# An adaLN block with attention and a sorted expert layer: places worked out behind the statistics, the second normalising ahead of the returned rows' copies, the last maximum between the shared products

## The chip, the cores and the metric

One NeuronCore of a Trainium2 chip runs the whole program in one launch. The metric is device time in microseconds (us). The engines are TensorE (PE, with its weight loads shown as PEld), VectorE (DVE), ScalarE (ACT), GpSimd (POOL) and SyncE (SP, which only issues transfers). They run on their own and wait for each other on semaphores.

## The reference

Eight batches of 512 rows with 256 columns go through a causal attention without a query projection, and then through a layer of 32 experts of which each row uses 6. Cut to what matters:

```python
h = layernorm(x) * (1 + ca) + sa                 # ca, sa, ga, cb, sb, gb: per batch, from c @ wmod
kv = h @ W.T;  K, V = kv[..., :256], kv[..., 256:]
x = x + ga * (h + softmax(causal(h @ K.T)) @ V)
h = layernorm(x) * (1 + cb) + sb
scores = sigmoid(h @ gate.T)                     # 32 experts
top 4 of 8 groups, then top 6 experts; their scores normalised, times 2.5
routed = sum over the 6 experts of weight * (silu(h @ g.T) * (h @ u.T)) @ dn.T
shared = (silu(h @ sg.T) * (h @ su.T)) @ sdn.T
out = x + gb * (routed + shared)
```

## The kernel before

The program has two stages. In the attention stage each batch is held as four tiles of 128 rows. In the block stage rows that lie sorted by expert in DRAM are worked through in 224 blocks of 128. The change lies in the attention stage.

`run_batches` calls one function, `attention(b, m, p, late, more)`, for b = 0 to 7 on each engine: 0 and 1 written out, 2 to 5 as a loop of two iterations with two calls, 6 and 7 written out. Each engine has its own body of `attention` (PE at L734, ACT at L988, DVE at L1359, POOL at L570), and the order of the instructions in these bodies is the order in which the engine works. Nothing else plans it. `late` is true from b = 1, and it means that the call also carries routing work of batch b - 1; `more` is true up to b = 6, and it means that the call also carries the start of batch b + 1.

What one late call does, engine by engine and in order, as far as it is spoken of later:

- PE: the shared expert's products of batch b - 1 (L688) in two halves; `turn(i)` transposes the probabilities of tile i (L740) and waits for the exponentials; `score(b, i)` ends with L731; `attend(i)` multiplies by V (L753); `rank_of` (L709 to L714) counts rows by expert and waits until DVE has both halves of the shared hidden values; then the transposes of the next batch's normalised tiles (L612), `share_out` (L695), the next batch's keys (L642), `back_h` (L669), `score(b + 1, 0)` and `score(b + 1, 1)` (L729, L731), the transposes of this batch's second normalising (L802, eight of them, each waiting for its tile), the next batch's values (L652), the router's logits (L812) and `back_rows` (L669).
- ACT: the exponentials (L994), tanh for the shared expert (L986), copies of the turned probabilities (L1002), `normal_front` (L919), copies of the keys (L959, L968), `return_h` (L946: two copies of the attention input, back in row form, from PSUM), `normal_rows` (L919 again: this batch's second normalising, waiting for the statistics), the modulated copies of it (L959), the values (L973), the router's exponential (L1030) and `return_rows` (L954), which waits until all rows of batch b - 2 have been scattered, for they lay in the same buffer.
- DVE: `choose_groups` and `choose_experts` (L1164 to L1204) with the first half of `share` inside; `row_max(b, 2)` (L1362); `output(0)` (L1373 to L1378); `share(b - 1, 1)` (L1248, then L1251 which reads what L1248 wrote); `row_max(b, 3)`; `output(1)`; `read_ranks` (L1210, L1211); `place` (L1225 to L1240: from the choice of experts to the row's place in the sorted order; its last instruction raises `pos_ready`); `sum_ahead` (L1138); `output(2)`, `output(3)` and the statistics (L1101 to L1132); `gate_share` (L1260); `row_max(b + 1, 0)` and `row_max(b + 1, 1)`; `add_share` (L1269).
- POOL: `scatter` (L562), one indirect transfer for each of 4 tiles x 6 experts: 24 a batch, in order, the first behind `pos_ready`.

At the end of call 6 DVE also works out the first table of blocks (L1279 to L1334), and at the end of call 7 PE goes over to the block stage (L849 to L893), whose results POOL scatters again (L591).

Of the kernel before, what the change touches and what calls it, by code (L numbers as in the profile page):

```python
# [27 lines left out]
def build_adaln_block(nc, x, wT, gateT, bias, guT, dnT, sguT, sdnT, cT, wmod, out):  # L28
    B, S, D = x.shape
# [32 lines left out]
    with ExitStack() as ctx:  # L62
        def sb(name, shape, dt=F32):
            return ctx.enter_context(nc.sbuf_tensor(name, shape, dt))
# [58 lines left out]
        late = sb("late", [P, 2 * NT * ROW + KI * S])  # L123
# [478 lines left out]
        def _(pe):  # L602
# [131 lines left out]
            def attention(b, m, p, late, more):  # L734
                def turn(i):


                    pe.wait_ge(probs_ready, NT * b + i + 1)
                    for j in range(i + 1):
                        last = nc.tensor.transpose(turned_in(i)[:, P * j:P * (j + 1)], probs[i % 2][:, P * j:P * (j + 1)],  # L740
                                                   ident[:])
                    last.then_inc(probs_turned, 1)

                def attend(i):
                    pe.wait_ge(pT_ready, NT * b + i + 1)
                    if i == 0:
                        pe.wait_ge(V_ready, 2 * b + 2)
                        if late:
                            pe.wait_ge(esig_ready, b)
                    elif i < NT - 1:  # L750
                        pe.wait_ge(o_scaled, NT * b + i)
                    for j in range(i + 1):
                        last = mm(attended_in(i)[:, 0:D], pT_s[i % 2][:, P * j:P * (j + 1)], V[:, j, :], start=(j == 0),  # L753
                                  stop=(j == i))
                    last.then_inc(attended, 1)
# [18 lines left out]
                turn(1)  # L774
                score(b, 3)
                attend(1)
                if late:
                    pe.wait_ge(share_hidden, KI * b)
                    rank_of(b - 1, bank[2][:, 0:NT * E], bank[3][:, 0:E])
                turn(2)  # L780
                turn(3)
                attend(2)
                attend(3)
                if more:
# [125 lines left out]
        def _(act):  # L910
# [23 lines left out]
            def normal_rows(b, p, m):  # L934

                act.wait_ge(stats_ready, b + 3)
                apart(act)
                normal(b, 0, norm2_normal)

            def return_h(b, p):  # L940

                if not (isinstance(b, int) and b < 2):
                    act.wait_ge(o_scaled, NT * (b - 1))
                for c, n in enumerate((6, 7)):
                    act.wait_ge(h_returned, 2 * b + c + 1)
                    copy(h[p][:, 2 * c:2 * c + 2, :].rearrange("p a d -> p (a d)"), bank[n][:]).then_inc(h_ready, 1)  # L946
# [14 lines left out]
            def copy_keys(b):  # L961
                for k in range(KD):
                    act.wait_ge(h_turned, KD * b + k + 1)
                    apart(act)
                    modulate(hT[:, k, :], bank[k][:], b, k, CA, SA).then_inc(hT_ready, 1)
                for c in range(KD):
                    act.wait_ge(kt_mm, KD * b + c + 1)
                    copy(KT[:, c, :], bank[c][:]).then_inc(KT_ready, 1)  # L968
# [19 lines left out]
            def attention(b, m, p, late, more):  # L988
                def exps(i):
                    keys = P * (i + 1)  # L990
                    act.wait_ge(max_ready, NT * b + i + 1)
                    if i >= 2:
                        act.wait_ge(probs_turned, NT * b + i - 1)
                    a(probs[i % 2][:, 0:keys], bank[4 + i % 2][:, 0:keys], ACT.Exp, bias=negmax[:, i:i + 1],  # L994
                      accum_out=rowsum[:, i:i + 1]).then_inc(probs_ready, 1)

                def copy_turned(i):

                    act.wait_ge(probs_turned, NT * b + i + 1)
                    if i >= 2:  # L1000
                        act.wait_ge(attended, NT * b + i - 1)
                    copy(pT_s[i % 2][:, 0:P * (i + 1)], turned_in(i)[:, 0:P * (i + 1)]).then_inc(pT_ready, 1)  # L1002

                exps(0)
                exps(1)
                if late:
                    share(b - 1, 0)
                copy_turned(0)
                exps(2)
                if late:  # L1010
                    share(b - 1, 1)
                copy_turned(1)
                exps(3)
                copy_turned(2)
                copy_turned(3)
                if more:
                    normal_front(b + 1, 1 - p)
                    copy_keys(b + 1)
                    return_h(b + 1, 1 - p)
                normal_rows(b, p, m)  # L1020
                if isinstance(b, int) and b == 0:
                    act.wait_ge(modT_ready, 2)
                for k in range(KD):
                    act.wait_ge(h2_turned, KD * b + k + 1)
                    apart(act)
                    modulate(h2T[:, k, :], bank[k][:], b, k, CB, SB).then_inc(h2T_ready, 1)
                if more:
                    copy_values(b + 1)
                act.wait_ge(logits_mm, b + 1)
                a(esig[:].rearrange("p t e -> p (t e)"), bank[7][:, 0:NT * E], ACT.Exp, scale=-1.0  # L1030
                  ).then_inc(esig_ready, 1)
                return_rows(b, p, m)
# [53 lines left out]
        def _(dve):  # L1086
# [152 lines left out]
                v.tensor_scalar(dest0[:], dest0[:], float(S * TOP_K), None, ALU.add)  # L1239
                v.tensor_scalar(pos[p][:], p8[:, :, 0:TOP_K], -1.0, None, ALU.add).then_inc(pos_ready, 1)  # L1240

            def share(b, c, to=2):

                dve.wait_ge(tanh_ready, KI * b + c + 1)
                if c == 0 and not (isinstance(b, int) and b == 0):
                    dve.wait_ge(share_added, b)
                    apart(dve)
                v.scalar_tensor_tensor(out=th[:], in0=th[:], scalar=1.0, in1=bank[to][:], op0=ALU.add, op1=ALU.mult  # L1248
                                       ).then_inc(share_steps, 1)
                dve.wait_ge(share_steps, KI * b + c + 1)  # L1250
                v.scalar_tensor_tensor(out=sh[:, c, :], in0=th[:], scalar=0.5, in1=bank[to + 1][:], op0=ALU.mult,  # L1251
                                       op1=ALU.mult).then_inc(share_hidden, 1)
# [106 lines left out]
            def attention(b, m, p, late, more):  # L1359
# [29 lines left out]
                    apart(dve)  # L1389
                output(0)  # L1390
                if late:
                    share(b - 1, 1)
                row_max(b, 3)
                output(1)
                if late:
                    read_ranks(b - 1, bank[2][:, 0:NT * E], bank[3][:, 0:E])
                    place(b - 1, 1 - p)
                if not (isinstance(b, int) and (b == 0 or b >= B - 2)):
                    sum_ahead(b + 2)
                output(2)  # L1400
# [21 lines left out]
                if more:  # L1422
                    row_max(b + 1, 0)
                    row_max(b + 1, 1)
                if not more:
                    take_table(1, bank[6], range(1), 0, FULL)
                if late:
# [211 lines left out]
```

## Time and profile before

| | us |
|---|---|
| median of 3 runs (739.69 to 742.54) | 740.56 |
| the profiled execution's own time | 737.66 |
| its span, first to last instruction | 735.9 |
| PE busy in the span | 674.3 |
| DVE busy in the span | 415.8 |
| ACT busy in the span | 377.2 |
| POOL busy in the span | 422.0 |

The span is divided by the profile into stretches, and the engines' busy times are averages over stages with different limits. Times in the views count from the span's start. In a timeline a row is a run of like instructions: its start, the time until the end of the last, the line and the operation, how many, and in brackets the time the engine was idle before it and what ended that. The ends of matmuls are modelled, so one row of PE may begin a little before the row above has ended.

### The profile page before, as it was taken

What the parts mean: (1) busy time and instruction counts of PE and PEld (TensorE: products, weight loads), DVE (VectorE), ACT (ScalarE), POOL (GpSimd) and SP (SyncE); (2) the same over time, 40 slices, a digit from 0 to 9 for tenths busy, and PEclk for the clock granted to TensorE, in tenths of its full rate; (3) what the DMA queues carried; (4) which work ended last, traced back from release to release, by engine and by line L of the source; (5) the groups of instructions that cost most, each with busy time, mean ns of one, the idle gap of its engine ahead of it and who ended that gap; (6) DMA issues with size and microseconds to landing.
All of it is one profiled execution on the core that took longest, in us unless ns stands there. A gap on an engine that the chain in (4) does not pass through costs nothing.

```text
span 735.9 us, 18618 instructions
## 1 busy us (share of the span) xinstructions
PE 674.3 (92%) x3390; PEld 525.8 (71%) x3391; DVE 415.8 (56%) x1489; ACT 377.2 (51%) x1179; POOL 422.0 (57%) x437
## 2 busy tenths in 40 slices
PE   5999999999999998699999999999998999989964
PEld 3665766566656665478778888888887877878844
DVE  5358686868686888655622222333345655646573
ACT  2454444444434342255566666666665656646630
POOL 1000757575757575766767777656656656646660
PEclk9999999999999999699999999999999999999987
DMA  5896223232323232956677777565588798777846
GB/s 175 282 352 218 111 94 119 86 120 85 118 85 120 92 121 93 344 167 200 208 237 253 233 240 224 165 188 176 172 301 299 261 311 287 272 233 254 280 177 229
DMA packets 85199, 146.82 MB, mean 200 GB/s; under 512 B 13827, under 2 KB 67485, under 8 KB 84896
## 3 DMA queue, kind: packets, MB, share of 16 engines
q1 hardware_dynamic: 60576, 87.02, 37.3%
q0 software_dynamic: 19968, 55.09, 20.2%
q10 hardware_dynamic: 4608, 4.20, 1.7%
q8 instruction: 15, 0.25, 0.1%
q14 instruction: 32, 0.26, 0.1%
HBM read 81.85 MB, written 68.59 MB: 204 GB/s over the span
## 4 chain that ended last, share of the span: by engine, by line
PE 44%; DVE 21%; DMA 11%; issue 9%; ACT 3%; SPq 2%; DVEq 1%; POOL 1%; POOLq 1%; ACTq 0%
PE bank L860 16%; PE bank L893 7%; DMA hT<-sorted_dram 6%; PE bank L849 4%; PE bank L688 4%; DMA y_dram<-h,place 4%; PE bank L652 3%; PE bank L872 2%; PE bank L812 2%; DVE dn_s L1374 2%; ACT dn_s L919 2%; DVE dn_s L1377 1%; DVE th L1248 1%; PE bank L904 1%; DVE st L1101 1%
## 5 line engine op out<-in xcount | busy, mean ns | idle before, releaser
L591 POOL DMA_INDIRECT y_dram<-h,place x224 | 229.2, 1023 | 133.1 <-issue 69.0
L562 POOL DMA_INDIRECT sorted_dram<-late,pos x192 | 189.5, 987 | 160.5 <-issue 124.5
L860 PE MATMUL bank<-gu_s,V 128*128 x896 | 234.4, 384 | 0.7 <-ACT V L1044 0.7
L860 PEld LDWEIGHTS bank<-gu_s,V 128*128 128x128 f32 x896 | 153.3, 191 | 14.9 <-issue 1.5
L893 PE MATMUL bank<-dn_s,h2T 128*128 x448 | 133.9, 381 | 0.2 <-ACT h2T L1056 0.2
L1064 ACT COPY h<-bank 128x256 f32<-128x256 f32 x224 | 83.6, 373 | 76.1 <-PE bank L893 58.4
L1050 ACT ACTIVATE h2T<-bank 128x128 f32<-128x128 f32 x224 | 62.9, 281 | 61.9 <-PE bank L860 61.3
L893 PEld LDWEIGHTS bank<-dn_s,h2T 128*128 128x128 f32 x448 | 85.2, 191 | 12.3 <-issue 0.8
L1044 ACT COPY V<-bank 128x256 f32<-128x256 f32 x224 | 84.7, 379 | 10.9 <-PE bank L849 10.9
L1056 ACT COPY h2T<-bank 128x128 f32<-128x128 f32 x224 | 63.8, 285 | 1.0 <-PE bank L872 0.5
L872 PE MATMUL bank<-ident,h2T 128*128 128x128 f32 x224 | 62.1, 277 | 2.3 <-DVE h2T L1474 2.3
L1474 DVE SCALAR_TENSOR_TENSOR h2T<-h2T,KT,bank 128x128 f32<-128x128 f32 x84 | 29.2, 347 | 57.3 <-ACT h2T L1050 49.8
L688 PE MATMUL bank<-h2T,shared 128*128 128x512 f32 x128 | 59.0, 606 | 2.7 <-DVE late L1251 2.7
L1474 DVE SCALAR_TENSOR_TENSOR h2T<-h2T,hT,bank 128x128 f32<-128x128 f32 x84 | 29.1, 347 | 37.7 <-ACT h2T L1050 27.8
L919 ACT ACTIVATE dn_s<-xs,shift,rs_y 128x256 f32<-128x256 f32 (+1 forms) x64 | 33.2, 590 | 24.3 <-DVE shift L1132 24.3
L688 PEld LDWEIGHTS bank<-h2T,shared 128*128 128x128 f32 x128 | 23.6, 194 | 29.5 <-issue 24.0
L994 ACT ACTIVATE dn_s<-bank,negmax 128x128 f32<-128x128 f32 (+3 forms) x32 | 16.9, 534 | 53.2 <-DVE negmax L1362 50.9
L849 PE MATMUL bank<-ident,hT 128*128 128x128 f32 x168 | 33.0, 279 | 11.0 <-DMA hT<-sorted_dram 10.9
L729 PE MATMUL bank<-KT,hT 128*128 128x128 f32 (+3 forms) x128 | 39.9, 441 | 0.0
L849 PEld LDWEIGHTS bank<-ident,hT 128*128 128x128 f32 x168 | 22.6, 141 | 23.5 <-DMA hT<-sorted_dram 14.6
L753 PE MATMUL bank<-V,dn_s 128*128 128x256 f32 x160 | 39.4, 385 | 0.0
L872 PEld LDWEIGHTS bank<-ident,h2T 128*128 128x128 f32 x224 | 31.6, 141 | 5.7 <-DVE h2T L1474 4.6
(187 smaller groups left out, 958.6 us busy)
## 6 DMA issues: line engine op xcount, KB each, us to landing
hT<-sorted_dram SPq DMA_DIRECT2D x84, 152.0 KB
KT<-sorted_dram SPq DMA_DIRECT2D x84, 152.0 KB
late<-y_dram SPq DMA_DIRECT2D x14, 768.0 KB
gu_s<-guT SPq DMA_DIRECT2D x2, 4096.0 KB, 28.1
shared<-y_dram SPq DMA_DIRECT2D x7, 768.0 KB
ga_all<-y_dram SPq DMA_DIRECT2D x7, 768.0 KB
sorted_dram<-pad SPq DMA_DIRECT2D x33, 152.0 KB
V<-sorted_dram SPq DMA_DIRECT2D x28, 152.0 KB
```

The source lines that it names most:

```text
L562: g.indirect_dma_start(out=sorted_dram[:, :], out_offset=bass.IndirectOffsetOnAxis(ap=pos[p][:, t, j:j + 1].bitcast(U32), axis=0), in_=row ...
L591: g.indirect_dma_start(out=y_dram[:, :], out_offset=bass.IndirectOffsetOnAxis(ap=dest[n][:, 0:1].bitcast(U32), axis=0), in_=yb[n], in_offs ...
L688: last = mm(bank[to + n][:], sgu_s[:, k, SI * n + P * c:SI * n + P * (c + 1)], h2T[:, k, :], start=(k == 0), stop=(k == KD - 1))
L849: last = nc.tensor.transpose(bank[n % 2][:, P * k:P * (k + 1)], xg[n][:, P * k:P * (k + 1)], ident[:])
L860: last = mm(bank[2 + n % 2][:, 0:2 * I], xgT[n % 2][:, P * k:P * (k + 1)], gu_s[:, k, bass.ds(e, 1), :].rearrange("p a n -> p (a n)"), sta ...
L872: nc.tensor.transpose(bank[4 + n % 2][:, 0:P], hs[n % 2], ident[:]).then_inc(hs_turned, 1)
L893: mm(bank[6 + n % 2][:, 0:D], hsT[n % 2], dn_s[:, bass.ds(e, 1), :].rearrange("p a n -> p (a n)"), start=True, stop=True).then_inc(y_mm, 1)
L1044: copy(xgT[n % 2], bank[n % 2][:, 0:D]).then_inc(xgT_ready, 1)
L1050: a(sg[n % 2], bank[2 + n % 2][:, 0:I], ACT.Silu).then_inc(silu_ready, 1)
L1056: copy(hsT[n % 2], bank[4 + n % 2][:, 0:P]).then_inc(hsT_ready, 1)
L1064: copy(yb[n], bank[6 + n % 2][:, 0:D]).then_inc(y_ready, 1)
L1474: v.scalar_tensor_tensor(out=hs[n % 2], in0=sg[n % 2], scalar=xg[n][:, bass.ds(WEIGHT + e, 1)], in1=bank[2 + n % 2][:, I:2 * I], op0=ALU.m ...
```

## The change

On PE, `turn(2)` and `turn(3)` come ahead of `rank_of`. On ACT, `normal_rows` comes ahead of `return_h`. On DVE, `share` can take a function that is called between its two instructions, and `row_max(b, 3)` is put there in late calls. On DVE, `place(b - 1)` comes behind `row_max(b + 1, 1)` in calls 1 to 5, and stays behind `read_ranks` in calls 6 and 7.

```diff
@@ PE, attention
                 attend(1)
+                turn(2)
+                turn(3)
                 if late:
                     pe.wait_ge(share_hidden, KI * b)
                     rank_of(b - 1, bank[2][:, 0:NT * E], bank[3][:, 0:E])
-                turn(2)
-                turn(3)
                 attend(2)
@@ ACT, attention
                     copy_keys(b + 1)
+                normal_rows(b, p, m)
+                if more:
                     return_h(b + 1, 1 - p)
-                normal_rows(b, p, m)
@@ DVE, share
-            def share(b, c, to=2):
+            def share(b, c, to=2, between=None):
...
                                        ).then_inc(share_steps, 1)
+                if between:
+                    between()
                 dve.wait_ge(share_steps, KI * b + c + 1)
@@ DVE, attention
                 output(0)
                 if late:
-                    share(b - 1, 1)
-                row_max(b, 3)
+                    share(b - 1, 1, between=lambda: row_max(b, 3))
+                else:
+                    row_max(b, 3)
                 output(1)
+
+                soon = isinstance(b, int) and b >= B - 2
                 if late:
                     read_ranks(b - 1, bank[2][:, 0:NT * E], bank[3][:, 0:E])
-                    place(b - 1, 1 - p)
+                    if soon:
+                        place(b - 1, 1 - p)
...
                 if more:
                     row_max(b + 1, 0)
                     row_max(b + 1, 1)
+                if late and not soon:
+                    place(b - 1, 1 - p)
                 if not more:
                     take_table(1, bank[6], range(1), 0, FULL)
                 if late:
```

## Rows read from the trace of the kernel before

**Rows 1.** Busy time by stretch: call 4, from values to values; PEclk is the clock.
```profile
158.02:194.63 36.61, 34.34 (x163) 23.41 (x163) 26.88 (x99) 16.34 (x35) 23.81 (x25) 1.00 0.28 103
```

**Rows 2.** The chain that ended last, in call 4: start, us, what.
```profile
178.88 0.15 DVE routing L1225
```

**Rows 3.** Timeline of DVE, second half of call 4 and the next choice.
```profile
178.56 0.18 DVE L1211 TENSOR_TENSOR hist<-hist,bank 128x32 f32 x1
...
181.64 0.17 DVE L1240 TENSOR_SCALAR pos<-p 128x24 int32<-128x24 f32 x1
181.72 1.40 DVE L1138 BATCH_NORM_STATS2 st<-xs 128x6 f32 x4
...
191.61 0.23 DVE L1132 SCALAR_TENSOR_TENSOR shift<-mv,rs_y 128x8 f32<-128x8 f32 x1
...
200.14 0.23 DVE L1164 TENSOR_SCALAR esig<-esig 128x128 f32<-128x128 f32 x1 [5.37 <-ACT esig L1030]
```

**Rows 4.** Timeline of ACT, second half of call 4.
```profile
189.16 0.58 ACT L968 COPY KT<-bank 128x512 f32<-128x512 f32 x1 [1.13 <-PE bank L642]
189.66 1.07 ACT L946 COPY h<-bank 128x512 f32<-128x512 f32 x2
192.06 2.08 ACT L919 ACTIVATE dn_s<-xs,shift,rs_y 128x256 f32 x4 [1.32 <-DVE shift L1132]
```

**Rows 5.** Timeline of PE, call 4, from the third and fourth turn on.
```profile
177.69 0.66 PE L740 MATMUL bank<-ident,dn_s 128*128 128x128 f32 x4 [0.61 <-ACT dn_s L994]
...
181.20 1.04 PE L612 MATMUL bank<-ident,dn_s 128*128 128x128 f32 x8
...
191.33 0.22 PE L731 MATMUL bank<-causal,ident_bf 128*128 128x128 bf16 x1
192.71 1.92 PE L802 MATMUL bank<-ident,dn_s 128*128 128x128 f32 x8 [1.17 <-ACT dn_s L919]
194.47 3.62 PE L652 MATMUL bank<-dn_s,hT 128*128 128x256 f32 x16
```

**Rows 6.** Timelines of DVE, PE and ACT round the last maximum of call 4.
```profile
174.82 0.68 DVE L1248 SCALAR_TENSOR_TENSOR th<-th,bank 128x512 f32<-128x512 f32 x1
...
176.14 0.68 DVE L1362 TENSOR_REDUCE negmax<-bank 128x1 f32<-128x512 f32 x1
...
175.26 0.22 PE L731 MATMUL bank<-causal,ident_bf 128*128 128x128 bf16 x1
...
176.85 0.69 ACT L994 ACTIVATE dn_s<-bank,negmax 128x512 f32<-128x512 f32 x1 [2.24 <-DVE negmax L1362]
```

**Rows 7.** Timeline of PE: the second normalising's transposes in calls 1 and 2.
```profile
82.94 1.91 PE L802 MATMUL bank<-ident,dn_s 128*128 128x128 f32 x8 [0.82 <-ACT dn_s L919]
...
119.38 1.92 PE L802 MATMUL bank<-ident,dn_s 128*128 128x128 f32 x8 [1.14 <-ACT dn_s L919]
```

**Rows 8.** Timeline of POOL: first scatters of two batches, a longer one, first of blocks.
```profile
182.79 0.96 POOL L562 DMA_INDIRECT sorted_dram<-late,pos  x1 [5.78 <-DVE pos L1240]
...
194.16 1.43 POOL L562 DMA_INDIRECT sorted_dram<-late,pos  x1 [0.30 <-issue]
...
219.62 0.96 POOL L562 DMA_INDIRECT sorted_dram<-late,pos  x1 [6.20 <-DVE pos L1240]
...
323.68 1.00 POOL L591 DMA_INDIRECT y_dram<-h,place  x1 [1.52 <-DVE place L1465]
```

**Rows 9.** Timeline of ACT: `return_rows` at the end of call 5.
```profile
237.11 1.07 ACT L954 COPY late<-bank 128x512 f32<-128x512 f32 x2 [0.25 <-PE bank L669]
```

**Rows 10.** DVE beside `add_share`, and at the end of call 6.
```profile
193.49 1.27 DVE L1269 TENSOR_TENSOR xs<-xs,late 128x512 f32 x2
...
264.73 0.42 DVE L1362 TENSOR_REDUCE negmax<-bank 128x1 f32<-128x256 f32 x1 [0.43 <-PE bank L731]
```

**Rows 11.** Call 7: the last score on PE, the last maximum on DVE.
```profile
284.20 0.22 PE L731 MATMUL bank<-causal,ident_bf 128*128 128x128 bf16 x1
...
284.69 0.68 DVE L1362 TENSOR_REDUCE negmax<-bank 128x1 f32<-128x512 f32 x1
```

## The prediction

> **What bounds the kernel now.** I read three views in this order. First the busy time by stretch, one call of `attention` at a time, from values to values [rows 1]: call 4 takes 36.61 us, PE is busy for 34.34 of them at the full clock (granted 1.00, the 2.4 GHz level), DVE for 26.88, ACT for 16.34, POOL for 23.81. PE is nearly full, so whatever DVE loses can give at most what PE spends waiting, and the question of this change is how long PE waits in a call and for whom. Second the chain of waits: in the second half of the call it runs along DVE, with `place` in it [rows 2], through both outputs and the statistics, and from there to ACT's second normalising and PE's transposes of it. Third the timelines, which show how close the others are behind: ACT waits 1.32 us for the statistics [rows 4], PE then 1.17 us for ACT [rows 5].
>
> PE's waiting in call 4 has three parts, and one of them doesn't show as idle. (a) `turn(3)` starts 0.61 us late, behind the last exponential [rows 5]. (b) The transposes L802 start at 192.71, where the instruction ahead, L731, began at 191.33 [rows 5]; between 1.17 us (the idle shown, from a modelled end) and 1.38 (start to start) are lost, and I take 1.33, nearer to the starts. (c) These eight transposes take 192.71 to 194.47, 1.76 us, because they follow ACT's tiles one by one; eight like them from tiles that lie ready take 181.20 to about 182.07 (1.04 with the modelled end, which is about 0.17 too long), 0.87 us [rows 5]. So 0.89 us of waiting counts as busy. Together 2.83 us a call, 0.3 more than `place` on DVE costs.
>
> **`place` behind the statistics (calls 1 to 5).** Its instructions lie between the end of L1211 at 178.56 + 0.18 = 178.74 and the start of L1138 at 181.72 [rows 3]. Instructions that don't chain overlap by about 0.08 (L1240 ends at 181.81, L1138 begins at 181.72), so L1138 moves to 178.66: 3.06 us off DVE's chain. The statistics ended at 191.61 + 0.23 = 191.84 and will end at 188.78 [rows 3]. What is late next: ACT isn't free before the second copy of the keys ends at 189.74 [rows 4]. The statistics are no longer the last, ACT's queue is.
>
> Its new place costs nothing while DVE's pause covers it: DVE waits 5.37 us for the router's exponential at the end of the call [rows 3]. The call gets shorter, which moves that exponential towards `place`. Worked out on the new times: `row_max(b + 1, 1)` follows PE's last score and ends near 191.6, `place` runs to 194.6, `add_share` (1.27 [rows 10]) to 195.9, and the exponential comes at 200.14 - 2.6 = 197.5. Cover left: 1.6 us; without it `place` would push the whole next call by what is missing. Nothing on PE or ACT waits for what is queued behind it, `add_share`, before the next choice.
>
> What `place` releases is POOL. `pos_ready` comes at about 194.6 instead of 181.8, 12.8 us later. A batch's 24 scatters take from 182.79 to 219.62 - 6.20 = 213.42, that is 30.63 us, 1.27 for each with its gap [rows 8]. A call of 34.0 us still holds them; POOL's pause of 6.20 shrinks to about 3.4. The one who waits for the scatters' end is ACT's `return_rows` a call later, at 237.11 before [rows 9], 231.9 after (two calls shorter by 2.6). The scatters end at 194.6 + 1.0 + 30.6 = 226.2. 5.7 us are left for the landing; no landing row stands here, and the bound from rows is that the whole transfer must end within 5.7 us of an issue that itself took 0.96. I take no wait.
>
> **Second normalising ahead of `return_h`.** Without it ACT would copy from 189.66 for 1.07 us [rows 4] before it turned to the statistics, and tiles would come until about 192.4. With it they start when the keys are copied. Four tiles take 2.08 us [rows 4]. `return_h` follows; its copies are wanted by PE only ahead of the logits, 3.45 us of values later, and the modulated copies that now queue behind it slip by about 0.4 us against the same cover. Costed at nothing; if that cover were gone, 0.4 us a call.
>
> **Last maximum between the products, turns ahead of the ranks.** In call 4 L1248 ends at 175.50 and the score it needs at 175.48, with L1362 at 176.14 behind the second product [rows 6]. Put between, it can start at 175.55, 0.59 earlier; the exponential follows from 176.85 to 176.26, and `turn(3)` from 177.69 to 177.10 [rows 5, 6]. `rank_of`, 0.26 us of PE time that stood ahead of both turns, now stands behind `turn(3)`, after L1251, which ends 0.6 later than before, at 176.84. PE resumes its products at 177.80 instead of 178.18: 0.38 gained of the 0.61. DVE's own sum is unchanged within 0.1: two instructions change places. The rank counts are there at 177.9, ahead of DVE's `read_ranks` at 178.4.
>
> In the written-out calls DVE is ahead of PE at this point, and there the moved maximum has to wait. In call 7 the score ends at 284.20 + 0.22 = 284.42; L1362 stood at 284.69 [rows 11] and moves only to 284.49, 0.2 earlier where call 4's moves 0.59; the 0.4 between them, less 0.1 for an overlap, is what the second product and `output(1)` slip: 0.3. That is a wait the change adds; queued behind it are the second product and everything of DVE, and call 7's chain is DVE's.
>
> **The sum for one call.** On the new times of call 4: everything of PE behind `turn(3)` is 0.38 earlier, so keys are copied at 189.36 and normalised tiles come from 189.3 to 191.4. PE is through with the scores for L802 at 191.38 - 0.38 = 191.00 and wants the fourth tile at 191.66, when it is there. Eight transposes in 0.87: the values start at 191.87 instead of 194.47 [rows 5]. **2.60 us**, with 0.28 us to spare on the last tile and 0.5 on the statistics. A call is then 34.0 us.
>
> **All calls.** Calls 3 and 5 run the same code as 4: 2.6 each. Call 2 also, but its L802 waited 1.14 rather than 1.17 [rows 7] and DVE stood a little further ahead at the maximum: 2.4. Call 1 is written out, L802 waited 0.82 [rows 7], and the moved maximum gains nothing: 0.82 + 0.16 (modelled end) + 0.87 = 1.85. Sum 1.85 + 2.4 + 3 x 2.6 = 12.05. Call 6 keeps `place`; DVE's work runs through without a pause up to the first table, except 0.43 us for PE's score [rows 10], so between 0.4 lost and 0.4 gained, 0 taken. Call 7: 0.3 lost, bounds 0 and 0.6. Call 0 has no `place` and no ranks: 0. Total **12.0 us less** up to the block stage.
>
> **The block stage** starts 12 us earlier and should keep its length. One thing doesn't come along whole. Batch 4's scatters start late and batch 5's place comes early (call 6), so POOL has two batches without a pause. Call 5's `pos_ready` comes near 194.6 + 36.8 - 9.45 = 222.0 (one batch on by the first scatters of [rows 8], less what calls 1 to 4 gain); with 1.0 to the first issue, 24 scatters run to 253.6, 24 more to 284.2, 24 of batch 6 to 314.8. Before, POOL began the block stage's scatters at 323.68 after waiting 1.52 [rows 8], so it was free at 322.16: it will be free 7.4 us earlier, while the block stage asks 12 earlier, at 323.7 - 12 = 311.7. POOL starts 3.1 behind. Pauses in the first blocks and eight buffers for results can absorb that; I take 0, with 12.0 - 7.4 = 4.6 as the other end.
>
> Against the profiled execution, 737.66 (span 735.9): 725.7. The median is 2.9 above that execution, so 740.56 - 12.0 = **728.6**, own range 727 to 730.5.
>
> **A rule that speaks against the move.** One scatter of call 4 took 1.43 instead of 0.96 [rows 8], at 194.16, in the middle of `add_share` from 193.49, a DVE instruction with two inputs in SBUF [rows 10]. The Trainium skill (GPSIMD Engine Reference, Specifications) says that POOL shares its SBUF interfaces with DVE instructions that have two SBUF inputs, and the row agrees. By that rule scatters that meet other DVE work than before could stretch too, which is the last rival.
>
> **Rivals.**
> - *The tiles still pace PE* (0.15). If DVE or ACT comes half a microsecond later than worked out, (c) stays: the spare time on the tiles is only 0.28. Then 0.87 x 5 = 4.4 less gain: 733.0. For it: the small margin; against: each of the two has its own 0.5.
> - *POOL's lag goes into the blocks* (0.08). The gain ends at POOL's own 7.4 us: 733.2.
> - *PE gets still denser* (0.07): the rest of (a) and the wait for the first product go too, 0.3 us in five calls: 727 or less, to 725.5.
> - *Nothing comes out* (0.07): the block stage waits for transfers and gives all back, 738 to 742.
> - *POOL becomes the bound, slower* (0.03). ACT can't write a row buffer before its scatters end. If one scatter with its gap took 1.43 + 0.30 = 1.73 throughout, a call would take 24 x 1.73 = 41.5 instead of 36.6, five calls 24 more: 765. It decides from 36.6 / 24 = 1.53 a scatter. Against it: today's scatters already run through 30.6 of 36.6 us of DVE's work at 1.27, and only that one stretched.
>
> **How the numbers follow.** The forecast has 0.60. The range holds it, denser PE, paced tiles and the lag: 725.5 to 735. A measurement of this kernel can tell about 0.5%, 3.7 us, from no change; faster by more holds 0.60 + 0.15 + 0.08 + 0.07 = 0.90, within 0.07, slower 0.03.
>
> **What would show it.** After: calls 2 to 5 near 34.0 us from values to values; L802 with next to no idle and 1.04 for eight; L740's third and fourth turn 0.3 idle; DVE's pause ahead of L1164 down from 5.37 to about 1.6; POOL's pause near 3.4, and none between batches 4, 5 and 6. Wrong would be: L802 still stretched (first rival), idle on ACT ahead of L954 (POOL too late), DVE without a pause ahead of L1164 (`place` not covered), or a block stage that is longer than before.

## The result and the profile after

The changed kernel takes 729.14 us (median of 4 runs, 728.08 to 730.19), the kernel before beside it 740.88 (4 runs, 739.69 to 742.54): a ratio of 0.987, 95% interval 0.983 to 0.991. Forecast were 728.6 and a range of 725.5 to 735. Executions more than 1.5% above the fastest of their kernel count as slow and are left out of every ratio: here and below these are four of the ten of the swap alone, its profiled one among them, and one of the kernel before. The profiled execution of after took 729.25 (span 727.5), 8.4 less than the one of before (737.66). The 3 us between this and the medians lie in the block stage, to which the last experiments come back.

Line numbers of after are one to three higher on DVE from `choose_groups` to the end of the attention stage: `place` is L1226 to L1241, the maximum L1365, `share` L1249 and L1254, the choice of groups begins at L1165, the statistics end at L1133. ACT's router exponential is L1031. PE's keep their numbers.

The busy time of call 4, from values to values, is the row that answers [rows 1]; columns are the stretch, its length, then the busy time of PE, PEld, DVE, ACT and POOL with their counts, PE's clock, the transfers' share and GB/s:

```profile
150.99:185.13 34.14, 33.47 (x164) 23.62 (x163) 26.78 (x99) 16.10 (x36) 23.54 (x24) 1.00 0.30 110
```

2.47 us are gone from a call whose shown idle of PE was 2.27: the busy time shrank too, from 34.34 to 33.47, as the forecast's part (c) wanted. The timeline of PE in the second half of this call, against [rows 5]:

```profile
170.06 0.66 PE L740 MATMUL bank<-ident,dn_s 128*128 128x128 f32 x4 [0.35 <-ACT dn_s L994]
170.55 0.22 PE L709 MATMUL bank<-sel,earlier 128*128 128x128 bf16 x1
...
184.04 0.22 PE L731 MATMUL bank<-causal,ident_bf 128*128 128x128 bf16 x1
184.09 1.04 PE L802 MATMUL bank<-ident,dn_s 128*128 128x128 f32 x8
184.97 3.62 PE L652 MATMUL bank<-dn_s,hT 128*128 128x256 f32 x16
```

L802 stands directly behind the last score, without idle, and its eight transposes take 1.04 instead of 1.92: they find their tiles ready. `turn(3)` waits 0.35 instead of 0.61, and `rank_of` (L709) comes behind it. ACT, against [rows 4]: the normalising follows the keys' copies at once, the returned rows' copies (L946) come behind it.

```profile
181.88 0.59 ACT L968 COPY KT<-bank 128x512 f32<-128x512 f32 x1 [1.13 <-PE bank L642]
182.36 2.08 ACT L919 ACTIVATE dn_s<-xs,shift,rs_y 128x256 f32 x4
184.34 1.04 ACT L946 COPY h<-bank 128x512 f32<-128x512 f32 x2
...
190.86 1.07 ACT L954 COPY late<-bank 128x512 f32<-128x512 f32 x2 [0.25 <-PE bank L669]
```

DVE, against [rows 3]: no `place` between L1212 and L1139, statistics through (L1133) 0.65 us before ACT wants them, and `place` in the pause at the end, of which 1.90 us are left. POOL, against [rows 8]: its pause ahead of batches 3 and 4 is 3.45 and 3.58 instead of 5.78 and 6.20, and batch 5 (243.16) follows batch 4 without one. The last row is the first scatter of the block stage.

```profile
171.52 0.18 DVE L1212 TENSOR_TENSOR hist<-hist,bank 128x32 f32 x1
171.62 1.39 DVE L1139 BATCH_NORM_STATS2 st<-xs 128x6 f32 x4
...
181.48 0.23 DVE L1133 SCALAR_TENSOR_TENSOR shift<-mv,rs_y 128x8 f32<-128x8 f32 x1
...
184.64 0.41 DVE L1226 TENSOR_TENSOR_SCAN routing<-sel 128x128 f32<-128x128 bf16 x1
...
190.65 0.23 DVE L1165 TENSOR_SCALAR esig<-esig 128x128 f32<-128x128 f32 x1 [1.90 <-ACT esig L1031]
...
188.46 1.12 POOL L562 DMA_INDIRECT sorted_dram<-late,pos  x1 [3.45 <-DVE pos L1241]
...
243.16 0.96 POOL L562 DMA_INDIRECT sorted_dram<-late,pos  x1 [0.30 <-DVE pos L1241]
...
315.51 1.00 POOL L591 DMA_INDIRECT y_dram<-h,place  x1 [0.30 <-issue]
```

The chain that ended last, by engine, tells the same in one line each, first before, then after:

```profile
PE 44%; DVE 21%; DMA 11%; issue 9%; ACT 3%; SPq 2%; DVEq 1%; POOL 1%; POOLq 1%; ACTq 0%
```

```profile
PE 59%; DMA 11%; DVE 9%; issue 7%; SPq 4%; ACT 2%; DVEq 1%; POOL 1%; POOLq 0%; ACTq 0%
```

Call by call, from values to values, with the forecast's gains:

| call | before | after | gain | forecast |
|---|---|---|---|---|
| 1 | 35.80 | 34.07 | 1.73 | 1.85 |
| 2 | 36.44 | 34.16 | 2.28 | 2.4 |
| 3 | 36.72 | 34.10 | 2.62 | 2.6 |
| 4 | 36.62 | 34.14 | 2.48 | 2.6 |
| 5 | 36.75 | 34.10 | 2.65 | 2.6 |
| 1 to 5 | | | 11.76 | 12.05 |

Call 6 ends for PE 0.81 earlier still, but there PE isn't the bound: it then waits longer for call 7's first product. DVE's chain is what counts from there on. Counted from the values of call 0, which this execution of after reached 0.39 earlier, `place` or no `place`, the end of call 7's statistics came 11.60 earlier, and PE's first block 11.09 (257.00 us behind those values instead of 268.09; the first block is taken from PE's first product of the block stage, L860).

### The profile page after: what moved, and what is told of

Its sections match the earlier page's. It is cut to its first block, busy times and chain, and to the rows that moved or that the text cites. A ratio compares the mean times of both kernels' runs of the same rounds, so it can differ in the third digit from the quotient of the medians.

```text
span 727.5 us, 18618 instructions
## 1 busy us (share of the span) xinstructions
PE 671.5 (92%) x3390; PEld 528.6 (73%) x3391; DVE 414.9 (57%) x1489; ACT 376.3 (52%) x1179; POOL 418.1 (57%) x437
## 4 chain that ended last, share of the span: by engine, by line
PE 59%; DMA 11%; DVE 9%; issue 7%; SPq 4%; ACT 2%; DVEq 1%; POOL 1%; POOLq 0%; ACTq 0%
PE bank L860 16%; PE bank L893 8%; DMA hT<-sorted_dram 7%; PE bank L688 7%; PE bank L849 4%; PE bank L695 3%; PE bank L652 3%; PE bank L642 3%; DMA y_dram<-h,place 3%; PE bank L753 3%; PE bank L729 2%; PE bank L872 2%; PE bank L812 2%; PE bank L669 2%; PE bank L904 1%
## 5 line engine op out<-in xcount | busy, mean ns | idle before, releaser
L591 POOL DMA_INDIRECT y_dram<-h,place x224 | 226.1, 1009 | 134.3 <-issue 69.3
L860 PE MATMUL bank<-gu_s,V 128*128 x896 | 235.3, 385 | 0.7 <-ACT V L1045 0.7
L860 PEld LDWEIGHTS bank<-gu_s,V 128*128 128x128 f32 x896 | 153.8, 192 | 14.8 <-issue 1.1
L1065 ACT COPY h<-bank 128x256 f32<-128x256 f32 x224 | 83.5, 373 | 76.5 <-PE bank L893 59.2
L893 PEld LDWEIGHTS bank<-dn_s,h2T 128*128 128x128 f32 x448 | 85.4, 191 | 12.6 <-issue 0.8
L994 ACT ACTIVATE dn_s<-bank,negmax 128x128 f32<-128x128 f32 (+3 forms) x32 | 16.9, 534 | 50.1 <-DVE negmax L1365 50.1
```

Source lines behind the costliest of these rows:

```text
L591: g.indirect_dma_start(out=y_dram[:, :], out_offset=bass.IndirectOffsetOnAxis(ap=dest[n][:, 0:1].bitcast(U32), axis=0), in_=yb[n], in_offs ...
L860: last = mm(bank[2 + n % 2][:, 0:2 * I], xgT[n % 2][:, P * k:P * (k + 1)], gu_s[:, k, bass.ds(e, 1), :].rearrange("p a n -> p (a n)"), sta ...
L893: mm(bank[6 + n % 2][:, 0:D], hsT[n % 2], dn_s[:, bass.ds(e, 1), :].rearrange("p a n -> p (a n)"), start=True, stop=True).then_inc(y_mm, 1)
L1065: copy(yb[n], bank[6 + n % 2][:, 0:D]).then_inc(y_ready, 1)
```

## The experiments

In what follows the attention stage is counted from the values of call 0 to the values of call 6: 217.29 us in before, 204.72 in after, 12.57 less. Times of the whole are medians, each beside the kernel before on the same chip.

### Which part carries the gain

**`place` alone.** The kernel before with this one move:

```diff
-                    place(b - 1, 1 - p)
+                    if soon:
+                        place(b - 1, 1 - p)
...
                     row_max(b + 1, 1)
+                if late and not soon:
+                    place(b - 1, 1 - p)
```

> The kernel before with one part of the change: place(b - 1) behind row_max(b + 1, 1) in calls 1 to 5. Theory (PE's waits are worth a gain only as far as the next in line allows): the statistics end 3.06 us earlier, but ACT first copies the returned rows (1.07 us) and only then normalises, so the tiles still pace L802; call 4 gains 193.0 against 194.5, about 1.4 us, call 1 about 1.1, five calls 6 to 7 us. Rival (place is all there is, the other two parts do nothing): 11 to 12 us as the whole change.

Measured: 731.38 against 739.20, ratio 0.990 (0.986 to 0.993). The attention stage takes 209.98, 7.3 us less, and calls 2 to 5 about 35.1: 1.63 less in call 4 and 7.2 in five calls, a little more than the 1.4 and the 6 to 7 expected. ACT and PE of call 4, in time's order:

```profile
184.74 1.07 ACT L946 COPY h<-bank 128x512 f32<-128x512 f32 x2
185.70 2.08 ACT L919 ACTIVATE dn_s<-xs,shift,rs_y 128x256 f32 x4
...
186.46 1.80 PE L802 MATMUL bank<-ident,dn_s 128*128 128x128 f32 x8
```

ACT no longer waits for DVE; it has its own copies of the returned rows to do first, and the tiles come one by one, so that PE's eight transposes are stretched to 1.80. This is the case that the forecast priced as its first rival.

**The swap on ACT alone**, `normal_rows` ahead of `return_h` in the kernel before, and **the turns alone**, PE's order and the last maximum between the products:

```diff
# the swap
+                normal_rows(b, p, m)
+                if more:
                     return_h(b + 1, 1 - p)
-                normal_rows(b, p, m)
# the turns
-                    share(b - 1, 1)
-                row_max(b, 3)
+                    share(b - 1, 1, between=lambda: row_max(b, 3))
...
+                turn(2)
+                turn(3)
                 if late:
                     pe.wait_ge(share_hidden, KI * b)
                     rank_of(b - 1, bank[2][:, 0:NT * E], bank[3][:, 0:E])
-                turn(2)
-                turn(3)
```

> The kernel before with one part: normal_rows ahead of return_h on ACT. Theory: in calls 1 to 5 the statistics come 1 us after return_h has ended, so nothing is gained; call 6's PE gets up to 0.6 us ahead, but DVE's table sets its end: 0 in all (within 0.5 us in the traces up to the block stage). Rival (ACT's order is what PE waited for): 1 us a call, 5 us.

> The kernel before with one part: turn(2) and turn(3) ahead of rank_of on PE, and row_max(b, 3) between the two products on DVE. Theory: PE's wait ahead of turn(3) falls from 0.61 to 0.35 us, but the chain is DVE's with place in it, so PE waits longer ahead of L802 instead; 0 in calls 1 to 6, call 7 0.3 us later: between 0 and 0.5 us slower up to the block stage. Rival (PE's time adds up): 0.4 us a call, 2 us less.

Measured against 739.20: 739.01 (the six executions of ten that go into the ratio), ratio 1.000 (0.995 to 1.005), and 741.71, ratio 1.002 (0.999 to 1.006). In call 5 of both profiled executions PE's clock stood at half (1.2 GHz) for 3.4 us, so I read calls 1 to 4: 35.78, 36.44, 36.71, 36.60 with the swap, which is before's to 0.02; 36.05, 36.59, 36.56, 36.77 with the turns, which is 0.4 more in sum. First ACT with the swap, then PE with the turns, in call 4:

```profile
192.68 2.08 ACT L919 ACTIVATE dn_s<-xs,shift,rs_y 128x256 f32 x4 [2.30 <-DVE shift L1133]
194.66 1.04 ACT L946 COPY h<-bank 128x512 f32<-128x512 f32 x2
```

```profile
177.82 0.66 PE L740 MATMUL bank<-ident,dn_s 128*128 128x128 f32 x4 [0.35 <-ACT dn_s L994]
...
193.44 2.14 PE L802 MATMUL bank<-ident,dn_s 128*128 128x128 f32 x8 [1.42 <-ACT dn_s L919]
```

With the swap ACT only waits longer for the statistics, 2.30 where it was 1.32, by the 0.98 that the two copies had filled. With the turns `turn(3)` waits 0.26 less and L802 0.25 more. Neither touches DVE's chain, and that sets the end of the call.

**The change without the swap**, and **the change without the turns**: the same edits, undone in the changed kernel.

> The changed kernel without one part: return_h stays ahead of normal_rows. Theory: as place alone plus the 0.4 us of the turns, 1.8 us in call 4, 8 to 9 us in all up to the block stage; the swap is thus worth 3 to 4 us once place is out of the way, though 0 without that. Rival (parts add up, swap worth 0): 12 us as the whole change.

> The changed kernel without one part: rank_of ahead of turn(2) and turn(3), row_max(b, 3) behind both products. Theory: PE's wait ahead of turn(3) is 0.6 us again in the loop's calls and now nothing downstream hides it: 0.3 to 0.4 us a call lost, 1.2 to 1.6 us in four calls; call 7 gives 0.3 back: 0.9 to 1.3 us slower than the whole change up to the block stage. Rival (part without effect): 0.

Measured: 728.62 against 739.20, ratio 0.985 (0.980 to 0.990), and 727.14 against 739.76, ratio 0.984 (0.977 to 0.990). The changed kernel, on the chip of the second, took 728.13, ratio 0.984 (0.977 to 0.991). The whole times can't tell these three apart; the attention stages can, since they repeat within 0.04 between executions of the changed kernel: 209.24 without the swap, 205.45 without the turns, 204.72 with both. PE's and ACT's rows of call 4, without the swap:

```profile
184.19 1.07 ACT L946 COPY h<-bank 128x512 f32<-128x512 f32 x2
185.15 2.08 ACT L919 ACTIVATE dn_s<-xs,shift,rs_y 128x256 f32 x4
...
185.91 1.81 PE L802 MATMUL bank<-ident,dn_s 128*128 128x128 f32 x8
```

and PE's without the turns:

```profile
172.40 0.66 PE L740 MATMUL bank<-ident,dn_s 128*128 128x128 f32 x4 [0.58 <-ACT dn_s L994]
...
186.10 1.04 PE L802 MATMUL bank<-ident,dn_s 128*128 128x128 f32 x8
```

So the shares of the 12.57 us of the attention stage are these:

| | alone | taken out of the change |
|---|---|---|
| `place` behind the statistics | 7.3 | |
| the swap on ACT | 0 | 4.5 |
| the turns | 0 (-0.4 in 4 calls) | 0.7 |

The parts alone sum to 7.3, together they give 12.6. The swap and the turns stand behind `place`: they pay only once DVE isn't late. Behind it they don't need each other, for the swap is worth 4.5 without the turns too (209.98 to 205.45), and the turns 0.7 without the swap (209.98 to 209.24).

Not all of this reaches the end of the stage. Call 6 gives PE 0.81, of which the swap has 0.72, but call 7 goes by DVE and returns it. Up to the end of call 7's statistics, counted in the same way, the whole change is worth 11.60 (237.91 instead of 249.51), `place` alone 7.44 (242.07), and taken out of the change the swap 3.63 (241.53) and the turns 0.53 (238.43). The swap lies within the 3 to 4 us that were expected, the turns below the 0.9 to 1.3.

Taken out of the change the turns cost 0.73 in calls 1 to 6, and call 7 gives 0.20 back (values of call 6 to L802: 33.76 without, 33.96 with). By call they are not all of one sign:

| call | 1 | 2 | 3 | 4 | 5 | 6 |
|---|---|---|---|---|---|---|
| without the turns | 33.96 | 34.28 | 34.45 | 34.32 | 34.47 | 33.97 |
| with them (after) | 34.07 | 34.16 | 34.10 | 34.14 | 34.10 | 34.15 |

**The turns in the looped calls alone.** Calls 1, 6 and 7 are written out, and there the turns cost something. In after's call 1 DVE is ahead of PE and the moved maximum waits for its score, and the fourth turn waits 0.35 us:

```profile
66.10 0.69 DVE L1365 TENSOR_REDUCE negmax<-bank 128x1 f32<-128x512 f32 x1 [0.42 <-PE bank L731]
...
67.66 0.66 PE L740 MATMUL bank<-ident,dn_s 128*128 128x128 f32 x4 [0.35 <-ACT dn_s L994]
```

```diff
+                looped = not isinstance(b, int)
+                if looped:
+                    turn(2)
+                    turn(3)
...
-                if late:
+                if late and not isinstance(b, int):
                     share(b - 1, 1, between=lambda: row_max(b, 3))
                 else:
+                    if late:
+                        share(b - 1, 1)
                     row_max(b, 3)
```

> The changed kernel with the turns and the moved maximum in the looped calls 2 to 5 alone; calls 1, 6 and 7, which are written out, keep the order of before there. Without the turns anywhere, call 1 took 33.96 and call 6 33.97 from values to values, with them 34.07 and 34.15, while calls 2 to 5 took 34.28, 34.45, 34.32, 34.47 without and 34.16, 34.10, 34.14, 34.10 with them; in calls 1 and 7 of the changed kernel DVE's moved maximum waits 0.42 and 0.40 us for PE's score. Theory (in the written-out calls DVE is ahead of PE, so the moved maximum adds a wait there and the turns cost what they give elsewhere): calls 1 and 6 take 33.96 and 33.97, calls 2 to 5 as in the changed kernel, the attention stage from the values of call 0 to the values of call 6 is 204.4 instead of 204.72, call 7 another 0.2 to 0.3 shorter up to PE's L802; that moves the whole time by about 0.5 us, less than it can be told. Rival (the gain of the turns in a looped call depends on how the call ahead of it ended, so that they can't be taken apart): calls 1 and 6 or their neighbours come out elsewhere, and the stage stays at 204.7 or grows.

Measured: 727.93 against 739.21, ratio 0.985 (0.980 to 0.989); the attention stage 204.41; calls 33.95, 34.15, 34.10, 34.14, 34.10, 33.97; values of call 6 to L802 33.71. Each number is where the theory had it. In call 1 the fourth turn waits less in the old order than in the new one (L999 is the exponential's line in this kernel):

```profile
68.87 0.66 PE L740 MATMUL bank<-ident,dn_s 128*128 128x128 f32 x4 [0.26 <-ACT dn_s L999]
```

Call 7's statistics end 0.56 us earlier than after's, counted from the values of call 0. Its attention stage is the shortest of all the kernels here, by less than the whole time can tell.

### How late POOL may come

The forecast had a rival in which POOL's lag goes into the first blocks. Three kernels move that lag. Two hold POOL up with small memsets in call 7, ahead of batch 6's scatters, with nothing else changed (48 memsets of 8 columns in the first, measured twice; 192 of 2 columns in the second):

```diff
                 if late:
+                    if isinstance(b, int) and b == B - 1:
+                        for n in range(48):
+                            g.memset(spare[:, 8 * n:8 * n + 8], 0.0)
                     scatter(b - 1, 1 - p, SOONER)
```

One moves `place` in call 7 as well, which takes it off DVE's chain there and gives POOL its places later:

```diff
-                soon = isinstance(b, int) and b >= B - 2
+                soon = isinstance(b, int) and b == B - 2
```

> The changed kernel with 48 small memsets on GpSimd ahead of batch 6's scatters, so that GpSimd enters the block stage later by 3 to 7 us (the trace tells how much) than the 4 us it is behind already; nothing else. Theory (pauses of the first blocks absorb the lag): the block stage from PE's first block to the end as long as in the changed kernel, time the same within 1 us. Rival (the lag goes into the blocks, which would explain a block stage 3 us longer after the change than before): longer by what the memsets take.

> The changed kernel with place behind the statistics in call 7 too. Theory: in call 7 DVE with place in it ends last, PE idles 5.7 us ahead of L802; without place 2.7 us; the stage ends 3.0 us earlier, and if the granted clock stays at 1.0 over the shorter pause another 3 to 4.5 us come from L812, L669 and L688 at full clock; GpSimd begins batch 6's scatters 3 us later. So 3 to 7 us faster than the changed kernel. Rival (GpSimd's lag of then 10 us returns it): 0, or slower.

> The changed kernel with 192 small memsets on POOL ahead of batch 6's scatters, 4 times as many as in the run that held POOL up by 2.5 us (there the first scatter of the block stage stood at 318.03 instead of 315.51, and nothing else moved). Nothing else is added; PE, DVE and ACT of the attention stage have the same instructions. Expected at the place itself: some 8 to 10 us of POOL, the first scatter of the block stage near 324 to 325.5, 18.5 to 20 us behind the first block of PE, where it is 10.0 in the changed kernel, 12.6 with 48 memsets, 16.9 in the run with place late in call 7. Theory (POOL's lag is absorbed up to some point between 12.6 and 16.9 us and beyond it goes into the first blocks, through the buffers for results): PE idles in the first blocks, at least 2 us in 25, and the chain of waits shows the results' transfers there; the time is 2 to 6 us above the changed kernel of the same chip, since the lag is 3 to 5 us beyond what fitted. Rival (what cost the 2 us in the run with place late in call 7 was not POOL's lag but the clock or the sorted rows' late arrival): here the sorted rows come as late, so first blocks that read them wait on the transfers of sorted rows instead, or nothing is late at all and the time is that of the changed kernel within 1 us.

> The same kernel as in the run with 48 memsets ahead of batch 6's scatters, which measured 725.40, 2.7 below the changed kernel of the same chip, for no reason that its trace shows in the attention stage (204.74 us there, as without the memsets). Theory (the block stage differs by some us from one chip or launch to the next): the same time as the changed kernel beside it, within 1.5 us. Rival (a POOL that comes 2.5 us later into the blocks collides less with their loads): again 2 to 3 us below it.

Measured: 725.40, 0.981 (0.975 to 0.988), with 48 memsets and 727.20, 0.986 (0.981 to 0.992), with `place` late in call 7; on another chip 729.81, 0.990 (0.986 to 0.994), with 192 memsets and 728.98, 0.989 (0.985 to 0.993), again with 48. All their attention stages are 204.7. What the lag does is seen in the blocks. DVE reads the ninth block's destinations into the place that the first block's scatter must have left; the table gives this scatter's start, DVE's reading and ACT's eighth copy of a result (L1065), all behind the first block of PE, and what DVE and PE idled at that point:

| kernel | first scatter | DVE reads | DVE's idle time | PE's wait | eighth copy |
|---|---|---|---|---|---|
| before | 6.70 | 13.95 | 0.65 (no wait) | 0 | 20.55 |
| after | 10.01 | 14.52 | 1.22 | 0 | 20.54 |
| 48 memsets | 12.63 | 16.99 | 3.70 | 0 | 20.54 |
| 48 memsets, again | 12.54 | 18.04 | 4.75 | 0.57 | 21.55 |
| `place` late in call 7 | 16.85 | 19.52 | 6.22 | 2.05 | 24.62 |
| 192 memsets | 16.88 | 19.54 | 6.19 | 2.01 | 24.74 |

DVE's reading in before and in after; only the second waits for a transfer:

```profile
330.93 0.15 DVE L1465 TENSOR_SCALAR place<-hT 128x1 int32 x1 [0.65 <-issue]
```

```profile
320.01 0.15 DVE L1474 TENSOR_SCALAR place<-hT 128x1 int32 x1 [1.22 <-DMA y_dram<-h,place]
```

DVE and PE with 192 memsets, and the stretch of PE right behind its wait (the clock is the last column but two):

```profile
325.60 0.15 DVE L1478 TENSOR_SCALAR place<-hT 128x1 int32 x1 [6.19 <-DMA y_dram<-h,place]
...
326.27 0.33 PE L876 MATMUL bank<-ident,h2T 128*128 128x128 f32 x1 [2.01 <-DVE h2T L1487]
...
327.00:330.20 3.20, 3.20 (x9) 2.54 (x8) 1.77 (x7) 0.28 (x1) 2.59 (x3) 0.50 0.87 259
```

It is POOL's lag that does it, whatever makes it: a lag of 16.9 costs 4.1 us with `place` and 4.2 with memsets, and DVE waits for the results' transfer and not for sorted rows. Half of this is idle; most of the other half is the clock, which was granted at half for 3.4 us behind the wait. Up to 10.0, where the change stands, nothing is lost; near 12.6 it begins. There the landing decides: from the scatter's start to DVE's reading it was 4.4 us in the first execution with 48 memsets, which lost nothing, and 5.5 in the second, which lost 1.0.

`place` late in call 7 was expected 3 to 7 us faster and isn't: 727.20 stands beside 728.13 of the changed kernel on the same chip, within the spread. Its first block came 2.1 us earlier than after's (254.90 instead of 257.00 behind the values of call 0), for with `place` gone DVE stood waiting for PE ahead of the third output, and the blocks then took the 2.1 back and 2 more.

```profile
277.29 0.16 DVE L1376 RECIPROCAL rinv<-rowsum 128x1 f32<-128x1 f32 x1 [0.80 <-PE bank L753]
```

The 48 memsets took 2.6 us of POOL where 3 to 7 were expected, the 192 took 6.9 where 8 to 10 were, and whole it came out 1.2 above the changed kernel beside it (2 to 6 expected), with intervals that overlap. So the 4.1 and 4.2 us are shown at the eighth block; how much of them is left at the end stays open. The 2.7 us by which the first run with 48 memsets lay below the changed kernel did not come again: 728.98 against 728.62.

### What one pair of profiles can't tell

> The changed kernel once more, for the spread of the block stage from one execution to the next: attention stage within 0.1 us of the first profile (PE's first block at 305.5), block stage 419 to 423 us. If the block stage stays at 422 and the kernel before's at 419, the change lengthens it by 3; if it scatters by 2 to 3 us, one pair of profiles can't say so.

> The changed kernel beside the two, for comparison on one chip. Theory: 12 us (0.984, between 0.981 and 0.988) below the kernel before; attention stage 204.7 us from the values of call 0 to the values of call 6; block stage between 418 and 426 us, as in the executions so far, and not one fixed length.

Measured: 728.13, 0.984 (0.977 to 0.991), and 728.62, 0.988 (0.984 to 0.992). The attention stage was 204.74 and 204.76. From PE's first block to the end it was 425.8 and 419.9, and 422.0 in after's first profile, for the same code; before's was 418.9. The stretch of 425.8 lies above the 419 to 423 expected. Counting the result above, three comparisons of the whole time gave 11.7, 11.6 and 8.6 us of gain; the last ratio lies at the end of the range that was expected. The turns alone, which enter the blocks as before does (first scatter 6.7 behind the first block), took 422.2 from there to the end. So the 3.1 us that seemed lost between the first two profiles (8.4 of gain where the medians give 11.7) need not be the change's: one kernel differs by more than that from one execution to the next.

Most of this spread goes with PE's clock. Within that stretch it was granted at half for 17.1 us in before and in the execution of 419.9, for 22.5 in after's first and 26.1 in that of 425.8. In all fourteen profiles it was 15.5 to 29.6 us, and the stretch 418.2 to 425.8; with half of the time at half clock taken off, 408.6 to 413.0 are left. Whether the clock comes first there, or the waits that it may follow, is not shown.

## Why the prediction was right, step by step

**PE's three waits** were the right quantity to count. (b) and (c) are gone, (a) went from 0.61 to 0.35 where 0.3 was forecast. A call was to last 34.0; calls 2 to 5 last 34.10 to 34.16. One remark beside them doesn't hold: the three waits, 2.83 us together, are not 0.3 more than `place` costs, for its instructions keep DVE busy for 2.66 us, and the forecast's own sum takes 3.06 off the chain for it. Nothing was worked out from it.

**`place` off the chain, `place` into the pause**: DVE's cover was to be 1.6 and is 1.80 to 2.42 in calls 1 to 5. POOL's pause was to be 3.4 and is 3.45 and 3.58. ACT has no wait for the scatters ahead of L954 (0.25 for PE, as before [rows 9]).

**The swap "costed at nothing"** was right of its cost: returned rows and modulated copies delay nothing. Its gain I had worked into the sum for one call without giving it a price; in calls 1 to 5 it is 3.8 us (174.37 without the swap, 170.57 with it), somewhat less than the price that the paced tiles had as a rival, 0.87 x 5 = 4.4.

**The turns** were mis-sized. The sum gave 0.38 us to each looped call and nothing to call 1; they are worth 0.12 to 0.37 in calls 2 to 5, 1.02 in sum, and cost 0.11 in call 1 and 0.18 in call 6. What the forecast saw of call 7, DVE ahead of PE at the last maximum, holds for every written-out call, where the moved maximum waits 0.40 to 0.42 for PE's score. It holds in part for calls 2 and 4 too: there it waits 0.18 and 0.17, and the turns are worth 0.12 and 0.18; in calls 3 and 5 it doesn't wait, and they are worth 0.35 and 0.37, close to the 0.38 that the forecast worked out from call 4 without such a wait.

**Call 1, 2, 3 to 5**: 1.73 for 1.85 (0.11 of the 0.12 are those turns), 2.28 for 2.4, 7.75 for 7.8. **Call 6**: DVE's chain gained 0.1 (the choice that follows it began at 261.28 instead of 273.51; 0.39 of that is the earlier start, 11.76 are calls 1 to 5), for 0 within 0.4. **Call 7**: the moved maximum now waits 0.40 for PE's score, as worked out from [rows 11], and its chain lost 0.23 (25.13 instead of 24.90 from the choice to the end of the statistics), for 0.3:

```profile
272.22 0.69 DVE L1365 TENSOR_REDUCE negmax<-bank 128x1 f32<-128x512 f32 x1 [0.40 <-PE bank L731]
```

My total left that 0.3 out: 12.05 - 0.3 is 11.75 and not 12.0, and 11.60 came up to the end of the last statistics.

**The block stage** was to begin 12 us earlier, and this step failed by a term that the sum didn't have. 0.51 of the 11.60 went before the first block. PE's clock is at half for 13.7 us round the end of call 7 in both kernels; from L812 of call 7 to the first block PE took, in before and in after:

```profile
302.75:316.98 14.23, 13.56 (x44) 8.90 (x45) 7.66 (x28) 3.05 (x7) 10.88 (x12) 0.75 0.85 312
```

```profile
290.76:305.50 14.74, 14.07 (x45) 9.12 (x45) 7.74 (x28) 3.06 (x7) 11.08 (x13) 0.73 0.83 306
```

The same work at 0.73 instead of 0.75 is 0.51 longer: the half clock began 3.7 us into PE's idle time in after and 2.5 us in before, and covered 8.0 us of this stretch instead of 7.0. That POOL starts the blocks later was foreseen (3.1 forecast; 10.01 - 6.70 = 3.3 behind the first block), and that it would be absorbed was right; the runs above show how little more would have fitted.

**The rule against the move**: the scatters' mean went from 987 to 983 ns. In before one scatter of each call from 1 to 5 took 1.43 to 1.46; in after none of these calls has one above 1.19, and the one that meets `add_share` is now mostly the first of a batch (1.12 in call 4, begun 0.3 us before `add_share` ended). The Trainium skill (GPSIMD Engine Reference, Specifications) has POOL share its SBUF interfaces with DVE instructions of two SBUF inputs; the trace agrees, and the move made the price smaller, not larger. The rival built on it, 765, needed a lengthening of every scatter, and none of it is there.

## What to carry to other kernels

Count a full engine's waiting in three forms: the idle that is shown, the start that slips behind an idle engine, and instructions that are stretched because their inputs come one by one; the third counts as busy. When several engines are late for one point by different amounts, an edit that is worth nothing alone can be worth nearly a third of the gain behind another one, so price the edits in the order in which the lateness ends, not one by one. Before work is moved later for a queue that has slack, look for the first reader that needs the queue's results again: here it was the ninth block, and it had about 2.5 us left.

## What the runs showed of the hardware that I had not expected

PE's clock fell to half for 3.4 us in call 5 of both experiments in which L802 still waits 0.8 to 1.4 us in each of calls 1 to 5, the swap alone and the turns alone, and values that take 3.62 at 2.4 GHz took 5.31 and 5.12 there. In before, with the same waits as the swap alone, it did not fall in that call, and in none of the executions with `place` moved did it fall in calls 1 to 6. A wait of 2.0 us in the first blocks was followed by 3.4 us at half clock, both times, so that this wait cost twice what its idle time shows. Round the end of call 7 the half clock lasted 13.7 us in before and after, 10.2 with the swap alone, the turns alone, `place` late in call 7 and the turns in the loop alone; in the last of these the first block came 1.39 us earlier than after's, of which 0.56 are DVE's. What decides when it falls these runs don't settle.
